# The first stage of an attention and convolution kernel: normalisations folded into the weights, projections as three float32r products

## The chip, the cores and the metric

The kernel runs on one NeuronCore of a Trainium2 chip. The metric is the device time of one execution in microseconds (us). Before the change three runs gave a median of 5332.25 us, from 5329.99 to 5335.01.

The names of the engines in what follows: PE is TensorE (PE for its matmuls, PEld for its weight loads), DVE is VectorE, ACT is ScalarE, POOL is GpSimd and SP is SyncE, which issues the DMAs here.

## The reference

The input is an image of 512 channels by 4096 pixels. Layer 0 is attention over the pixels, with 16 heads of 32 channels; layer 1 is a linear attention with depthwise convolutions and a batch norm. The change touches only the beginning of layer 0:

```python
qn = group_norm(x, gn_w, gn_b)     # 32 groups of 16 channels, affine per channel
vn = group_norm(qn, gn_w, gn_b)    # the same once more on its result
q = conv1x1(qn, wq, bq)            # 512 x 512 by 512 x 4096, plus a bias per channel
k = conv1x1(vn, wk, bk)
v = conv1x1(vn, wv, bv)
attn = softmax(q k^T / sqrt(32))   # per head, 4096 x 4096
out = conv1x1(attn v, wo, bo)
x = (out + x) / sqrt(2)            # then layer 1
```

A group norm with its affine part is a factor and a shift for each channel, `qn = a0*x + b0` and `vn = a1*qn + b1`, once the means and variances of the groups are known.

## The kernel before

`conv_seq` runs five stages, one after the other, each between barriers: `stage_qkv` (normalisations and the three projections), `stage_attention`, `stage_output`, `stage_linear`, `stage_project`. The first hands q and k to the second through DRAM, each as a high and a low float32r part (`high`, `low`), and v as rows by pixel in the tile `v_tok`, which stays in SBUF.

In `stage_qkv` the pixels lie in 8 chunks of 512 (`CHUNKS`, `BANK`), the channels as 4 blocks of 128 partitions (`KC`). In order of time:

- SP loads the whole image into `xs` with four DMAs of 2 MB, a block of channels each, then the channel parameters (`par`), the matrix that averages over a group (`gmean`), the bias of v for all partitions (`bv_rows`), and the weights of q, k and v.
- DVE takes the statistics of each 128 x 512 piece (L146), and turns them into the factors and shifts `aff` of both norms (`affine`, L154 to L173). This is a chain of operations on 128 x 4 numbers, with four small float32 matmuls of PE (L256, L258) and two square roots of ACT (L215) in it.
- DVE applies the first norm to `xs` in place (L185); PE's first matmul waits for its first four instructions. ACT applies the second norm chunk by chunk into `vn` (L221).
- PE then has for each chunk 12 output tiles of 128 x 512 (`TILES`): four of q, four of k, four of v. A tile is four float32 matmuls (L286), one for each block of channels; a float32 matmul is two records of a weight load and a matmul in the trace.
- ACT reads each tile of q and k with its bias into `high` as float32r (L241), and DVE the remainder into `low` (L200). DVE adds the bias to v (L206). SP stores `high` and `low` (L124).

The order is written out by hand, with semaphores. There are 8 PSUM banks; tile g goes to bank g % 8. At the first tile of a chunk PE waits until all reads of the chunk before have ended (`v_done`, L275). `stage_output` has a product in three float32r parts already: `w_hi*att_hi`, `w_lo*att_hi` (both L857) and `w_hi*att_lo` (L862), with 128 x 128 weights and 128 x 512 data.

Of the kernel before, what the change touches and what calls it, by code (L numbers as in the profile page):

```python
# [15 lines left out]
P = 128  # L16
C = 512
# [38 lines left out]
def stage_qkv(nc, x, chan, wqT, wkT, wvT, bv, group_mean, scr, v_tok):  # L56


    with ExitStack() as ctx:
# [6 lines left out]
        xs = sb("a_x", [P, KC, N])  # L66
        w = {r: sb(f"a_w{r}", [P, KC, C]) for r in "qkv"}
        par = sb("a_par", [P, KC, 4])
# [12 lines left out]
        vn = sb("a_vn", [P, 2, KC, BANK])  # L81
        high = sb("a_high", [P, 2, 4, BANK], F32R)
        low = sb("a_low", [P, 2, 4, BANK], F32R)
        ps = [ctx.enter_context(nc.psum_tensor(f"a_ps{i}", [P, BANK], F32)) for i in range(8)]

        x_in = [sem(f"a_x_in{k}") for k in range(KC)]
        par_in = sem("a_par_in")
        w_in = sem("a_w_in")
# [7 lines left out]
        qn_ready = sem("a_qn_ready")  # L96
        vn_ready = sem("a_vn_ready")
# [4 lines left out]
        stored = [sem(f"a_stored_{r}") for r in "qk"]  # L102


        TILES = 12
        block = ctx.enter_context(nc.Block())

        @block.sync
        def _(sp):
            for k in range(KC):  # L110
                sp.dma_start(xs[:, k, :], x[k * P:(k + 1) * P, :]).then_inc(x_in[k], 16)
            sp.dma_start(par[:], chan).then_inc(par_in, 16)
            sp.dma_start(gmean[:], group_mean).then_inc(par_in, 16)
            sp.dma_start(bv_rows[:], bv.partition_broadcast(P)).then_inc(par_in, 16)
            for r, src in (("q", wqT), ("k", wkT), ("v", wvT)):
                sp.dma_start(w[r][:], src.rearrange("(k p) o -> p k o", p=P)).then_inc(w_in, 16)
            with sp.Fori(0, CHUNKS // 2) as i:
                for b in range(2):
                    n = i * 2 + b
                    for r, (hi_d, lo_d) in enumerate(((scr.qh, scr.ql), (scr.kh, scr.kl))):  # L120

                        sp.wait_ge(low_done, done(n * 8 + 4 * r + 4))
                        for dst, src in ((hi_d, high), (lo_d, low)):
                            sp.dma_start(  # L124
                                dst.rearrange("(k p) n -> p k n", p=P)[:, :, bass.ds(n * BANK, BANK)],
                                src[:, r, :, :].bitcast(F32)).then_inc(stored[r], 16)
            for s in stored:
                sp.wait_ge(s, done(CHUNKS * 2 * 16))

        @block.vector  # L130
        def _(dve):
            for s in (low_done, v_done):
                dve.sem_inc(s, CREDIT)
# [9 lines left out]
            for k in range(KC):  # L143
                dve.wait_ge(x_in[k], 16)
                for j in range(CHUNKS):
                    last = dve.bn_stats(stats[:, k, j, :], xs[:, k, j * BANK:(j + 1) * BANK])  # L146
# [27 lines left out]

            link(affine(0))

# [4 lines left out]
            link(affine(1))  # L181
            dve.sem_inc(coef, 1)
            for at in (slice(0, BANK), slice(BANK, N)):
                for k in range(KC):
                    dve.tensor_scalar(xs[:, k, at], xs[:, k, at], aff[:, 0, 0, k:k + 1],  # L185
                                      aff[:, 0, 1, k:k + 1], ALU.mult, ALU.add).then_inc(qn_ready, 1)

            with dve.Fori(0, CHUNKS // 2) as i:
                for b in range(2):
                    n = i * 2 + b  # L190
                    for m in range(8):
                        r, t = m // 4, m % 4
                        g = b * TILES + m
                        dve.wait_ge(high_done, done(n * 8 + m + 1))
                        if t == 0:

                            dve.wait_ge(stored[r], done(n * 32))
                        bias = par[:, t, 2 + r:3 + r]

                        dve.scalar_tensor_tensor(low[:, r, t, :], ps[g % 8][:], bias,  # L200
                                                 high[:, r, t, :].bitcast(F32), ALU.add,
                                                 ALU.subtract).then_inc(low_done, 1)
                    for t in range(4):
                        g = b * TILES + 8 + t
                        dve.wait_ge(mm_done, done(n * TILES + 8 + t + 1))
                        dve.tensor_tensor(v_tok[:, n * 4 + t, :], ps[g % 8][:], bv_rows[:],  # L206
                                          ALU.add).then_inc(v_done, 1)

        @block.scalar
        def _(act):  # L210
            act.sem_inc(high_done, CREDIT)
            act.sem_inc(vn_ready, CREDIT)
# [4 lines left out]
            act.wait_ge(qn_ready, KC)  # L217

            def normalise(n, b):
                for k in range(KC):  # L220
                    last = act.activation(vn[:, b, k, :], xs[:, k, bass.ds(n * BANK, BANK)], ACT.Identity,  # L221
                                          bias=aff[:, 1, 1, k:k + 1], scale=aff[:, 1, 0, k:k + 1])
                last.then_inc(vn_ready, 1)

            def pair(i, final):
                for b in range(2):
                    n = i * 2 + b
                    if not (final and b == 1):
                        act.wait_ge(qn_ready, 2 * KC)

                        act.wait_ge(mm_done, done(n * TILES))
                        normalise(n + 1, 1 - b)
                    for m in range(8):
                        r, t = m // 4, m % 4
                        g = b * TILES + m
                        act.wait_ge(mm_done, done(n * TILES + m + 1))
                        if t == 0:

                            act.wait_ge(stored[r], done(n * 32))
                            act.wait_ge(low_done, done(n * 8))  # L240
                        act.activation(high[:, r, t, :], ps[g % 8][:], ACT.Identity,  # L241
                                       bias=par[:, t, 2 + r:3 + r]).then_inc(high_done, 1)

            normalise(0, 0)
            with act.Fori(0, CHUNKS // 2 - 1) as i:
                pair(i, False)
            pair(CHUNKS // 2 - 1, True)

        @block.tensor
        def _(pe):  # L250
            for s in (mm_done, *stored):
                pe.sem_inc(s, CREDIT)
# [6 lines left out]
            pe.wait_ge(qn_ready, KC)  # L259
            pe.wait_ge(w_in, 16 * 3)  # L260
            with pe.Fori(0, CHUNKS // 2) as i:
                for b in range(2):
                    n = i * 2 + b
                    for m in range(TILES):
                        g = b * TILES + m
                        if m == 0 and b == 1:
                            pe.wait_ge(qn_ready, 2 * KC)
                        if m == 0:

                            pe.wait_ge(v_done, done(n * 4))  # L270
# [1319 lines left out]
```

## Time and profile before

| | |
|---|---|
| median of three runs | 5332.25 us |
| the profiled execution | 5332.55 us, of which the span of its instructions 5330.8 us |
| PE busy | 5102.7 us, 96% of the span |
| DVE, ACT, POOL busy | 75%, 52%, 58% |
| first stage | from 0 to about 384 us |

The span is the time from the first instruction to the last; 1.75 us lie outside it. The chain that ended last covers only the last 4% of the span, all of it in the last stage, so that it says nothing of the first one. Since the stages stand one after the other with barriers between, the first stage is read by itself: what it takes off its own end, the later stages start earlier by.

### The profile page before, as it was taken

The numbers are of one execution on the slowest core, as the hardware profiler recorded it, in microseconds if no ns is written. First come the engines' busy times: TensorE is split into PE (matmuls) and PEld (weight loads), VectorE is DVE, ScalarE is ACT, GpSimd is POOL, SyncE is SP. The second block draws the span as 40 slices with busy tenths as digits, with TensorE's granted clock in tenths as the row PEclk, the third lists the DMA queues.
The fourth block names the chain that finished last, engine by engine and source line by source line (L and its number), as shares of the span: only waits on it lengthen the run. The fifth ranks groups of instructions, "written<-read, shape, count | busy, mean of one in ns | idle before, by whom it ended". The sixth has DMA issues, their size and how long they took to land. (4 is left out here: it accounts for less than half of the span.)

```text
span 5330.8 us, 97583 instructions
## 1 busy us (share of the span) xinstructions
PE 5102.7 (96%) x31976; PEld 2498.0 (47%) x31976; DVE 3992.7 (75%) x5122; ACT 2791.8 (52%) x5168; POOL 3101.9 (58%) x1336
## 2 busy tenths in 40 slices
PE   6989999999999999999999999999978999999887
PEld 3434444444444444444444444444436655555333
DVE  3228888888888888888888888888835887677533
ACT  1114666666666666666666666666651334433401
POOL 0005888888888888888888888888850000000000
PEclk9997999999999999999999999999979999999998
DMA  3230010010100000000101010011121000000254
GB/s 152 94 116 20 11 28 23 13 26 12 28 23 16 24 20 19 26 14 23 28 11 28 11 26 25 13 26 43 41 96 54 12 31 22 31 22 25 81 160 158
DMA packets 97275, 217.89 MB, mean 41 GB/s; under 512 B 12848, under 2 KB 22192, under 8 KB 93616
## 3 DMA queue, kind: packets, MB, share of 16 engines
q1 hardware_dynamic: 96816, 211.85, 12.5%
q8 instruction: 278, 4.55, 0.4%
q14 instruction: 181, 1.48, 0.1%
HBM read 131.07 MB, written 80.22 MB: 40 GB/s over the span
## 5 line engine op out<-in xcount | busy, mean ns | idle before, releaser
L703 DVE TENSOR_REDUCE b_mx<-b_pmax 128x1 f32<-128x512 f32 x4096 | 2518.6, 682 | 499.6 <-PE b_pmax L533 495.1
L669 ACT ACTIVATE b_prob<-b_pscore 128x512 f32<-128x512 f32 x4096 | 2183.7, 609 | 1233.4 <-PE b_pscore L548 1225.0
L514 POOL TENSOR_TENSOR b_sums<-b_sums,b_prob 128x1024 f32<-128x1024 f32 x1024 | 2444.7, 2387 | 441.4 <-DVE b_sums L722 306.4
L533 PE MATMUL b_pmax<-b_kst,b_qst 96*128 96x512 f32 x4096 | 1849.3, 455 | 35.4 <-DMA b_qst<-scratch_ql 15.0
L548 PE MATMUL b_pscore<-b_qst,b_kst 98*128 98x512 f32 x4096 | 1644.6, 402 | 19.5 <-ACT b_prob L669 9.7
L533 PEld LDWEIGHTS b_pmax<-b_kst,b_qst 96*128 96x128 f32 x4096 | 776.5, 190 | 1088.2 <-DVE b_mx L703 740.0
L561 PE MATMUL b_pout<-b_prob,b_vst 128*32 128x512 f32 x8192 | 994.0, 603 | 0.0
L508 POOL TENSOR_TENSOR b_sums<-b_prob 128x1024 f32<-128x1024 f32 x256 | 607.9, 2375 | 453.2 <-ACT b_prob L669 448.3
L548 PEld LDWEIGHTS b_pscore<-b_qst,b_kst 98*128 98x128 f32 x4096 | 778.4, 190 | 144.1 <-ACT b_prob L669 56.1
L1337 DVE SCALAR_TENSOR_TENSOR d_dsum<-d_ypad,d_dw,d_dsum 128x2048 f32<-128x2048 f32 x288 | 681.7, 2367 | 10.2
L722 DVE TENSOR_TENSOR b_sums<-b_prob 128x1024 f32<-128x1024 f32 x256 | 475.6, 1858 | 49.0 <-ACT b_prob L669 49.0
L1120 POOL TENSOR_TENSOR d_num_w<-d_vks,d_mask 128x128 f32<-128x128 f32 x8 | 5.6, 697 | 763.5 <-ACT d_vks L1298 763.5
L561 PEld LDWEIGHTS b_pout<-b_prob,b_vst 128*32 128x32 f32 x8192 | 214.8, 109 | 490.4 <-issue 351.3
L1148 PE MATMUL d_pmain<-v_tok,d_w 128*128 128x512 f32 x768 | 353.0, 603 | 17.6 <-DVE d_tv_x L1321 11.0
L1164 PE MATMUL d_pdw<-d_ypad,d_wtap 32*32 32x512 f32 x9600 | 313.1, 599 | 3.2 <-ACT d_piece_x L1262 2.4
L1256 ACT ACTIVATE d_piece_x<-d_pdw 32x512 f32<-32x512 f32 x192 | 112.8, 588 | 310.6 <-PE d_pdw L1164 308.0
L573 PE MATMUL b_pden<-b_sums,b_ones 128*1 128x512 f32 x2048 | 266.6, 592 | 1.1 <-POOL b_sums L514 1.1
L1164 PEld LDWEIGHTS d_pdw<-d_ypad,d_wtap 32*32 32x32 f32 x9600 | 214.7, 103 | 96.1 <-issue 18.4
L1444 PE MATMUL f_ps<-f_num,f_w 128*128 128x512 f32 x512 | 222.0, 597 | 35.4 <-DVE f_num L1489 35.4
L1148 PEld LDWEIGHTS d_pmain<-v_tok,d_w 128*128 128x128 f32 x768 | 139.3, 191 | 186.3 <-issue 176.2
L200 DVE SCALAR_TENSOR_TENSOR a_low<-a_ps,a_par,a_high 128x512 fp32r<-128x512 f32 x64 | 48.0, 751 | 182.9 <-ACT a_high L241 182.9
L1334 DVE TENSOR_SCALAR d_dsum<-d_ypad,d_dw 128x2048 f32<-128x2048 f32 x12 | 15.4, 1286 | 219.3 <-ACT d_piece_c L1249 219.3
(129 smaller groups left out, 2314.4 us busy)
## 6 DMA issues: line engine op xcount, KB each, us to landing
b_kst<-scratch_kh SPq DMA_DIRECT2D x32, 512.0 KB, 9.3
b_qst<-scratch_qh SPq DMA_DIRECT2D x128, 128.0 KB, 2.5
scratch_att<-b_outn SPq DMA_DIRECT2D x128, 128.0 KB
scratch_num<-d_num SPq DMA_DIRECT2D x64, 256.0 KB, 2.0
f_num<-scratch_num SPq DMA_DIRECT2D x8, 2048.0 KB, 10.1
f_rden<-scratch_rden SPq DMA_DIRECT2D x64, 256.0 KB, 9.4
a_x<-in_x SPq DMA_DIRECT2D x4, 2048.0 KB, 14.5
scratch_qh<-a_high SPq DMA_DIRECT2D x8, 1024.0 KB, 4.0
```

The costliest lines, as they stand in the source:

```text
L508: pool.tensor_tensor(a_, p[:, 0, :], p[:, 1, :], ALU.add).then_inc(pool_added, 1)
L514: pool.tensor_tensor(acc, acc, p[:, step, :], ALU.add).then_inc(pool_added, 1)
L533: pe.matmul(pmax[max_bank(place_of(u, m))][:], qst[0:SUMS, b, t * P:(t + 1) * P], kst[0:SUMS, par, j * BANK:(j + 1) * BANK], start=True, s ...
L548: pe.matmul(pscore[score_bank(hs)][:], kst[0:FULL, par, kt * P:(kt + 1) * P], qst[0:FULL, b, at], start=True, stop=True).then_inc(scored, 1)
L561: mm = pe.matmul(pout[row:row + HD, :], vst[:, par, kt, :], prob[:, kt % PBUF, half * BANK:(half + 1) * BANK], start=(pair == 0), stop=(pa ...
L573: mm = pe.matmul(pden[row:row + 1, :], ones[:], sums[:, o % 2, s, half * BANK:(half + 1) * BANK], start=(o == 0), stop=(o == OCTS - 1))
L669: act.activation(prob[:, kt % PBUF, half * BANK:(half + 1) * BANK], pscore[score_bank(hs)][:], ACT.Exp, scale=SCALE).then_inc(exped, 1)
L703: dve.tensor_reduce(mx[:, b, t, j:j + 1], pmax[max_bank(place_of(u, m))][:], AX.X, ALU.max).then_inc(max_read, 1)
L722: dve.tensor_tensor(sums[:, b, 1, :], prob[:, b * OCT + 4, :], prob[:, b * OCT + 5, :], ALU.add).then_inc(dve_added, 1)
L1148: mm = pe.matmul(pmain[:], w[:, b, k, :], x1[:, k, n * BANK:(n + 1) * BANK], start=(k == 0), stop=(k == KC - 1))
L1164: mm = pe.matmul(pdw[r][c * BLK:(c + 1) * BLK, :].rearrange("p (r c) -> p r c", c=IMG), wtap[rows, b, tap, :], ypad[rows, b, y:y + ROWS, d ...
L1337: add = dve.scalar_tensor_tensor(acc, src, dw[:, b, tap:tap + 1], acc, ALU.mult, ALU.add)
```

## The change

Three things change in `stage_qkv`; no other function does.

1. The image is not normalised any more. The factor of the norm goes into the weights (`a0*wq`, `a1*a0*wk`, `a1*a0*wv`), and the shift into the biases: PE multiplies the weights with the shift per channel, as 32 float32 matmuls of one column (L294) for q and k, and for v as four matmuls with the shift spread over 128 columns (L315).
2. Each float32 product becomes three float32r products: high weights by high x, high weights by low x, low weights by high x. ACT makes the high parts (`high_x`, `high_w`), DVE the low ones (`low_x`, `low_w`). A tile has 12 matmuls of 128 x 512 in place of four.
3. The image is loaded in eight DMAs of one chunk each, with rows of 2 KB, into the place of `v_tok`, where the chunk's values later go. The loops over chunks are written out, and a tile waits for the last reader of its own bank only.

The first piece shows PE at the beginning of its program, before: the four small matmuls of the norms, then the first projection of q (`a_x` by `a_wq`).

```order
L256 MATMUL a_ps<-a_mv,a_gmean 128x4
L258 MATMUL a_ps<-a_spread,a_gmean 128x4
L256 MATMUL a_ps<-a_mv,a_gmean 128x4
L258 MATMUL a_ps<-a_spread,a_gmean 128x4
L261 UNCONDITIONAL_BRANCH
L261 ISA
L275 ISA
L286 ISA
L286 MATMUL a_ps<-a_x,a_wq 128x512
```

The same place now:

```order
L286 MATMUL a_ps<-a_mv,a_gmean 128x4
L288 MATMUL a_ps<-a_spread,a_gmean 128x4
L286 MATMUL a_ps<-a_mv,a_gmean 128x4
L288 MATMUL a_ps<-a_spread,a_gmean 128x4
L294 MATMUL a_ps<-a_aff,a_wq 128x1 x16
L294 MATMUL a_ps<-a_aff,a_wk 128x1 x16
L332 MATMUL a_ps<-a_x_hi,a_w_hi_q 128x512 x4
L336 MATMUL a_ps<-a_x_lo,a_w_hi_q 128x512 x4
L340 MATMUL a_ps<-a_x_hi,a_w_lo_q 128x512 x4
```

The 32 matmuls of one column now stand between the norms and the first projection, and a tile's four matmuls have become twelve.

The second piece shows DVE after the last coefficient of the second norm, before: the normalisation of the image in place.

```order
L171 TENSOR_TENSOR a_aff<-a_rstd,a_par 128x4
L172 TENSOR_TENSOR a_tmp<-a_mean,a_aff 128x4
L173 TENSOR_TENSOR a_aff<-a_par,a_tmp 128x4
L185 TENSOR_SCALAR a_x<-a_x,a_aff 128x512 x4
L185 TENSOR_SCALAR a_x<-a_x,a_aff 128x3584 x4
```

The same place now; `a_bias` is what the one-column matmuls give, `a_wide` the shift spread out for v:

```order
L188 TENSOR_TENSOR a_aff<-a_par,a_tmp 128x4
L206 TENSOR_TENSOR a_tmp<-a_aff 128x4
L207 TENSOR_TENSOR a_aff<-a_aff,a_tmp 128x4
L208 TENSOR_TENSOR a_aff<-a_aff 128x4
L194 SCALAR_TENSOR_TENSOR a_w_lo_q<-a_wq,a_aff,a_w_hi_q 128x512 x4
L213 TENSOR_TENSOR a_bias<-a_ps,a_par 128x4 x2
L194 SCALAR_TENSOR_TENSOR a_w_lo_k<-a_wk,a_aff,a_w_hi_k 128x512 x4
L216 COPY a_wide<-a_aff 128x128 x4
L194 SCALAR_TENSOR_TENSOR a_w_lo_v<-a_wv,a_aff,a_w_hi_v 128x512 x4
L153 TENSOR_TENSOR a_x_lo<-v_tok,a_x_hi 128x2048
```

The passes over the image are gone; three more links of the chain, the low parts of the weights and the low part of the second chunk have come, and the low parts of k and v stand behind both biases.

The third piece shows ACT now at its beginning; before, there were the table load, the two square roots (L215) and then the first four `a_vn`.

```order
L248 ACT_TABLE_LOAD
L248 ACTIVATE a_x_hi<-v_tok 128x2048 x2
L260 ACT_TABLE_LOAD
L260 ACTIVATE a_sd<-a_var 128x4 x2
L253 ACTIVATE a_w_hi_q<-a_wq,a_aff 128x512 x4
L253 ACTIVATE a_w_hi_k<-a_wk,a_aff 128x512 x4
L253 ACTIVATE a_w_hi_v<-a_wv,a_aff 128x512 x4
L278 ACTIVATE a_high<-a_ps,a_bias 128x512 x8
```

A second table load, two high parts of the image and twelve high parts of weights stand ahead of the first read of a tile.

The core of the diff:

```diff
-            for k in range(KC):
-                sp.dma_start(xs[:, k, :], x[k * P:(k + 1) * P, :]).then_inc(x_in[k], 16)
+            for n in range(CHUNKS):
+                sp.dma_start(xs(n), x.rearrange("(k p) n -> p k n", p=P)[
+                    :, :, n * BANK:(n + 1) * BANK]).then_inc(x_in[n], 16)
...
+            def low_x(n):
+                dve.wait_ge(x_high, n + 1)
+                if n >= 2:
+                    dve.wait_ge(mm_done, (n - 1) * TILES)
+                dve.tensor_tensor(x_lo[:, n % 2, :, :], xs(n), x_hi[:, n % 2, :, :].bitcast(F32),
+                                  ALU.subtract).then_inc(x_low, 1)
...
+            low_w("q", 0)
+            for r in range(2):
+                dve.wait_ge(shift_mm, r + 1)
+                dve.tensor_tensor(bias[:, r, :], ps[6 + r][:, 0:KC], par[:, :, 2 + r], ALU.add).then_inc(bias_ready, 1)
+            low_w("k", 1)
...
+            for n in range(CHUNKS):
+                if 2 <= n + 1 < CHUNKS:
+                    high_x(n + 1)
+                for m in range(8):
...
-            with pe.Fori(0, CHUNKS // 2) as i:
...
-                        if m == 0:
-
-                            pe.wait_ge(v_done, done(n * 4))
...
+            pe.wait_ge(coef, 2)
+            for r, name in enumerate("qk"):
+                pe.wait_ge(w_in[name], 16)
+                for t in range(KC):
+                    for k in range(KC):
+                        mm = pe.matmul(ps[6 + r][:, t:t + 1], w[name][:, k, t * P:(t + 1) * P], aff[:, r, 1, k:k + 1],
+                                       start=(k == 0), stop=(k == KC - 1))
+                mm.then_inc(shift_mm, 1)
...
+                    if m >= 8:
+                        pe.wait_ge(low_done, n * 8 + m - 8 + 1)
+                    elif n and m < 4:
+                        pe.wait_ge(low_done, (n - 1) * 8 + m + 4 + 1)
+                    elif n:
+                        pe.wait_ge(v_done, (n - 1) * 4 + m - 4 + 1)
+                    elif m >= 6:
+                        pe.wait_ge(bias_ready, m - 6 + 1)
...
+                    for k in range(KC):
+                        pe.matmul(ps[g % 8][:], *operands(hi, x_hi, k), start=(k == 0), stop=False)
+                    if m == 0:
+                        pe.wait_ge(x_low, n + 1)
+                    for k in range(KC):
+                        pe.matmul(ps[g % 8][:], *operands(hi, x_lo, k), start=False, stop=False)
+                    if n == 0:
+                        pe.wait_ge(w_low, (r + 1) * KC)
+                    for k in range(KC):
+                        mm = pe.matmul(ps[g % 8][:], *operands(lo, x_hi, k), start=False, stop=(k == KC - 1))
+                    mm.then_inc(mm_done, 1)
```

## Rows read from the trace of the kernel before

**Rows 1.** Busy us in one stretch: length, PE, PEld, DVE, ACT, POOL, granted clock, DMA.

```profile
41.08:383.40 342.32, 334.68 (x768) 146.35 (x768) 77.20 (x99) 66.83 (x96) 0.00 (x0) 1.00 0.25 98
```

**Rows 2.** Instructions in order of time (start, us, engine), the first 42 us.

```profile
4.35 0.45 SPq L116 DMA_DIRECT2D a_wq<-in_wqT  x1
5.45 15.66 SPq L116 DMA_DIRECT2D a_wv<-in_wvT  x1
8.69 19.56 DVE L146 BATCH_NORM_STATS2 a_stats<-a_x 128x6 f32<-128x512 f32 x32 [8.69 <-DMA a_x<-in_x]
36.76 0.20 ACT L215 ACTIVATE a_sd<-a_var 128x4 f32<-128x4 f32 x1 [4.75 <-DVE a_var L163]
38.21 0.16 DVE L172 TENSOR_TENSOR a_tmp<-a_mean,a_aff 128x4 f32<-128x4 f32 x1
38.40 0.16 DVE L173 TENSOR_TENSOR a_aff<-a_par,a_tmp 128x4 f32<-128x4 f32 x1
41.08 1.22 PE L286 MATMUL a_ps<-a_x,a_wq 128*128 x1 [4.56 <-DVE a_x L185]
```

**Rows 3.** The same view, PE's weight loads of the first projections.

```profile
42.09 0.34 PEld L286 LDWEIGHTS a_ps<-a_x,a_wq 128*128 128x128 f32 x1 [0.52 <-issue]
42.95 0.34 PEld L286 LDWEIGHTS a_ps<-a_x,a_wq 128*128 128x128 f32 x1 [0.52 <-issue]
...
47.65 0.19 PEld L286 LDWEIGHTS a_ps<-a_x,a_wq 128*128 128x128 f32 x1 [0.24 <-issue]
48.08 0.19 PEld L286 LDWEIGHTS a_ps<-a_x,a_wq 128*128 128x128 f32 x1 [0.24 <-issue]
```

**Rows 4.** The same view, DVE's last reads of v tiles.

```profile
380.18 0.69 DVE L206 TENSOR_TENSOR v_tok<-a_ps,a_bv_rows 128x512 f32 x1 [2.73 <-PE a_ps L286]
383.61 0.69 DVE L206 TENSOR_TENSOR v_tok<-a_ps,a_bv_rows 128x512 f32 x1 [2.74 <-PE a_ps L286]
```

**Rows 5.** The same view, PE in `stage_output`, the three-part product.

```profile
3977.82 0.63 PE L857 MATMUL c_pout<-c_att_hi,c_w_lo 128*128 128x512 f32 x1
3978.24 0.63 PE L857 MATMUL c_pout<-c_att_hi,c_w_hi 128*128 128x512 f32 x1
...
4067.86 0.39 PE L857 MATMUL c_pout<-c_att_hi,c_w_hi 128*128 128x512 f32 x1
...
4073.35 0.39 PE L857 MATMUL c_pout<-c_att_hi,c_w_hi 128*128 128x512 f32 x1
```

**Rows 6.** Lines L256 and L857: durations in ns (least, median, most).

```profile
L256 PE MATMUL a_ps<-a_mv,a_gmean x4: 346/354/375, 29.6 to 34.7; 128*128 128x4 f32 x4
...
L857 PEld LDWEIGHTS c_pout<-c_att_hi,c_w_hi x128: 187/188/330, 3977.2 to 4077.2; 128*128 128x128 f32 x128
```

**Rows 7.** In order of time: PE's matmuls of few columns.

```profile
29.58 0.56 PE L256 MATMUL a_ps<-a_mv,a_gmean 128*128 128x4 f32 x2 [29.58 <-DVEq L156]
4199.65 1.05 PE L1208 MATMUL d_pvk<-d_tv_c,d_tk 128*128 128x129 f32 x8
```

**Rows 8.** Groups by line and shape: busy us, mean ns, idle before.

```profile
L200 DVE SCALAR_TENSOR_TENSOR a_low<-a_ps,a_par,a_high 128x512 fp32r<-128x512 f32 x64 | 48.0, 751 | 182.9 <-ACT a_high L241 182.9
L908 DVE TENSOR_TENSOR c_att_lo<-c_att,c_att_hi 128x2048 fp32r<-128x2048 f32 x8 | 18.3, 2283 | 7.3 <-ACT c_att_hi L889 7.3
L889 ACT ACTIVATE c_att_hi<-c_att 128x2048 fp32r<-128x2048 f32 x8 | 15.3, 1912 | 64.5 <-DVE c_att L902 64.5
L221 ACT ACTIVATE a_vn<-a_x,a_aff 128x512 f32<-128x512 f32 x8 | 5.9, 804 | 16.9 <-PE a_ps L286 13.1 <-DVE a_x L185 3.8
```

**Rows 9.** DMA issues: KB each, us from issue to landing (median).

```profile
scratch_kl<-a_low SPq DMA_DIRECT2D x8, 1024.0 KB, 6.1
c_odd<-scratch_att SPq DMA_DIRECT2D x8, 1024.0 KB, 8.0
a_wq<-in_wqT SPq DMA_DIRECT2D x1, 1024.0 KB, 23.8
a_wv<-in_wvT SPq DMA_DIRECT2D x1, 1024.0 KB, 28.0
```

More of the change, by code:

```diff
@@ L115, in _ @@
             for r, src in (("q", wqT), ("k", wkT), ("v", wvT)):
[L116 to L126, printed above, removed]
+                sp.dma_start(w[r][:], src.rearrange("(k p) o -> p k o", p=P)).then_inc(w_in[r], 16)
+            for n in range(CHUNKS):
+                for r, (hi_d, lo_d) in enumerate(((scr.qh, scr.ql), (scr.kh, scr.kl))):
+                    sp.wait_ge(low_done, n * 8 + 4 * r + 4)
+                    for dst, src in ((hi_d, high), (lo_d, low)):
+                        sp.dma_start(dst.rearrange("(k p) n -> p k n", p=P)[:, :, n * BANK:(n + 1) * BANK],
+                                     src[:, r, :, :].bitcast(F32)).then_inc(stored[r], 16)
             for s in stored:
[L128 removed]
+                sp.wait_ge(s, CHUNKS * 2 * 16)
         @block.vector
         def _(dve):
[L132 to L133 removed]
             links = 0
@@ L188, in _ @@
[L188 to L207, printed above, removed]
+            low_w("q", 0)
@@ new lines, in _ @@
+            for r in range(2):
[3 more added lines that the diff above has]
+            for k in range(KC):
+                last = dve.tensor_copy(wide[:, k, :], aff[:, 1, 1, k:k + 1].to_broadcast([P, P]))
+            last.then_inc(wide_ready, 1)
+            low_w("v", 1)
+            for n in range(CHUNKS):
+                if n + 1 < CHUNKS:
+                    low_x(n + 1)
+                for m in range(8):
+                    r, t = m // 4, m % 4
+                    dve.wait_ge(high_done, n * 8 + m + 1)
+                    if t == 0 and n:
+                        dve.wait_ge(stored[r], n * 32)
+                    dve.scalar_tensor_tensor(low[:, r, t, :], ps[(n * TILES + m) % 8][:], bias[:, r, t:t + 1],
+                                             high[:, r, t, :].bitcast(F32), ALU.add,
+                                             ALU.subtract).then_inc(low_done, 1)
+                if n == 0:
+                    dve.wait_ge(shift_mm, 3)
+                    link(dve.tensor_tensor(bv_rows[:], bv_rows[:], ps[4][:], ALU.add))
+                    dve.sem_inc(bias_ready, 1)
+                for t in range(4):
+                    g = n * TILES + 8 + t
+                    dve.wait_ge(mm_done, g + 1)
+                    dve.tensor_tensor(v_tok[:, n * 4 + t, :], ps[g % 8][:], bv_rows[:], ALU.add).then_inc(v_done, 1)
@@ L216, in _ @@
             act.wait_ge(coef, 1)
[L217 to L247, printed above, removed]
+            high_w("q", 0)
+            act.wait_ge(coef, 2)
+            high_w("k", 1)
+            high_w("v", 1)
+            for n in range(CHUNKS):
+                if 2 <= n + 1 < CHUNKS:
+                    high_x(n + 1)
+                for m in range(8):
+                    r, t = m // 4, m % 4
+                    act.wait_ge(mm_done, n * TILES + m + 1)
+                    if n == 0:
+                        act.wait_ge(bias_ready, r + 1)
+                    elif t == 0:
+                        act.wait_ge(stored[r], n * 32)
+                        act.wait_ge(low_done, n * 8)
+                    act.activation(high[:, r, t, :], ps[(n * TILES + m) % 8][:], ACT.Identity,
+                                   bias=bias[:, r, t:t + 1]).then_inc(high_done, 1)
         @block.tensor
         def _(pe):
-            for s in (mm_done, *stored):
-                pe.sem_inc(s, CREDIT)
             pe.wait_ge(par_in, 16 * 3)
```

114 lines of the change are left out of this document (72 added, 42 removed).

## The prediction

> **What bounds the kernel now.** I read the table by stretch first, since the five stages stand behind barriers and the change is in the first one alone. The reader is to see there that PE is busy for 334.68 of the 342.32 us between its first projection and the end of the stage, with DVE at 77.20 and ACT at 66.83 [rows 1]. So the stage is a run-up of 41.08 us and then PE's matmuls. The view in order of time gives the parts of both. In the run-up DVE is the bound: its statistics begin when the first 2 MB of the image have landed, and run without a gap for 19.56 us, 0.611 for each of 32 pieces; then comes the chain on small tiles up to 38.56, and the image is normalised before PE may start at 41.08 [rows 2]. PE's weight loads then lie 0.86 us apart at first and 0.43 from 47.65 on [rows 3]: half speed, the lower of the two clock levels (1.2 GHz), for the first 6 us after PE was nearly idle, then 2.4 GHz. (The stretch's granted clock is given as 1.00 throughout; the distances of the records are what I go by.) At full speed a tile of 8 records takes 3.43 us, as the distance of DVE's reads of the last two shows [rows 4].
>
> The 342.3 us thus split so: 96 tiles of 3.43 are 329.3; the slow beginning costs about 2.7 (seven distances from 42.09 to 47.65 take 5.56 for 3.0, and the first two records 1.01 for 0.86 [rows 2, 3]); the remaining 10.3 lie at the seven borders between chunks, 1.5 each, where PE waits until the last read of v has ended and starts anew.
>
> **The change part by part.**
>
> *Twelve float32r matmuls for four float32 ones.* The kernel has this product already, in its third stage: twelve matmuls of the same shapes per tile. There two tiles take from 4067.86 to 4073.35 [rows 5], so one takes 2.745 us, 0.229 a matmul. For 96 tiles: 96 x (3.43 - 2.745) = **-65.8 us**. Bounds: a float32 record of 0.43 is two passes over 512 columns, 0.214 each [rows 3], and no pass can be taken for faster than that: 1152 x 0.214 = 246.5, 17 us better. The other end, weight loads that don't lie beside matmuls, is a rival below. I take the third stage, because shape, type and order are the same; there weights and data change with each matmul as well.
>
> The Trainium skill has a rule that speaks against this ("TensorE: Matmul & The Clock Gate", Part 3, The mechanism): a weight load lies beside a running matmul only where the two use different row groups. All weights here fill all 128 rows, so by that rule every load would stand ahead of its matmul. The trace does not agree: a load takes 188 ns at the median [rows 6], and two matmuls of 0.214 with their loads do not fit into the 0.46 that they take [rows 5].
>
> *The borders between chunks.* A tile now waits for the reader of its own bank. Those are the tiles eight before it, 20 us old, so nothing is left to wait for: **-10.3 us**. What must be ready in time: the high part of the next chunk (1.912 us on ACT) and its low part (2.283 on DVE) [rows 8] are made one chunk, 33 us, ahead. DVE per chunk: 8 x 0.751 [rows 8], 4 x 0.69 [rows 4] and 2.28 are 11 of 33 us. If this cover went, a border would again cost up to the 1.5 it costs now.
>
> *The run-up, up to the coefficients.* The image comes in rows of 2 KB. The weights have the same shape of DMA: from wq's landing at 4.35 + 23.8 to wv's at 5.45 + 28.0 are 5.3 us for 2 MB, 2.65 for 1 MB [rows 2, 9]. If the first 2 MB are there at 8.69 now, the first chunk will be at about 6.0 and the eighth at 6.0 + 7 x 2.65 = 24.6. A chunk's statistics are 4 x 0.611 = 2.44. The low part of chunk 0 (2.28) stands among them behind chunk 2, so that DVE ends that at about 16.0, and five chunks later is at 28.2; the statistics end at 8.69 + 19.56 = 28.25 before. I take **0**. Bounds: nothing gains more than the 2.65 by which it starts earlier; a pair of 1 MB loads in the third stage needs 8.0 us [rows 9], and eight chunks at 4.0 would end the statistics about 8 us later. The second table load on ACT falls into the time in which ACT has nothing to do ahead of its square roots, the second of which comes at 36.76 [rows 2]. The chain itself stays, with three more links of 0.2 (the distance of L172 and L173): coefficients at 38.56 + 0.6 = 39.2 [rows 2]. Meanwhile ACT, free from 36.96, has made the high part of wq (4 pieces at no more than 0.80 [rows 8]: done at 40.2), and DVE the low part at about 42.
>
> *The one-column matmuls.* They are new on the path: nothing of PE's can pass them. 32 float32 matmuls are 64 records with a weight load each. The nearest row at low clock: two records of four columns take 0.56 us with 0.354 for one [rows 6, 7], so they lie 0.206 apart; 64 x 0.206 = 13.2. Bounds: eight records of 129 columns take 1.05 us at the high clock, 0.13 each [rows 7], which gives 8.4; 0.28 each (0.56 / 2) gives 17.9. I take the first, since PE was idle before. The first projection then starts at 39.2 + 13.2 = 52.4 in place of 41.08: **+11.3 us**. By a price that the same page has (section LDWEIGHTS: columns over 1.2 GHz, 107 ns for 128) the stream would take 6.8 us, and the sum below would be 6.4 better; no row shows such a stream by itself.
>
> *Behind it.* DVE waits with the low parts of k and v for both biases. From the end of the stream it needs 0.4 for them, 2.8 for k, 0.8 for the copies, 2.8 for v and 2.3 for the low part of chunk 1, 9 us together, while PE is at the fifth tile only after 11 us, which is when it wants k. So nothing waits there. If the four q tiles took less than 4 us, PE would.
>
> *The slow beginning* stays as it was: about 6 us at half speed, 14 matmuls at 0.42 [rows 5] for 0.23, 2.8: **+0.1**. *The shift of v*: four float32 matmuls of 512 columns, 8 x 0.43 = **+3.4 us**, once.
>
> *The end.* The last tile's read by DVE is as before. The last stores (up to 6.1 us [rows 9]) must end within the four v tiles of the last chunk, 11 us now, 13.7 before: hidden; if not, the stage ends some us later. SP has nothing else in its queue.
>
> **Sum:** -65.8 - 10.3 + 11.3 + 0.1 + 3.4 = -61.3. From the profiled execution's 5332.55 (0.3 above the median shown): 5271.2 us.
>
> **The rivals.**
>
> *Weight loads not hidden (slower).* Each matmul would need 0.188 for its load and 0.214 for itself [rows 3, 6], 0.40 in place of 0.229: 1152 x 0.173 = 199 us more, 5271 + 199 = 5470. It decides from 0.282 a matmul on, where the 61.3 are used up (61.3 / 1152 = 0.053 over 0.229). It is what the page's rule would do. Against it is the third stage, for it only that v's tiles have the image as weights, which the third stage hasn't. 4 in 100.
>
> *A longer run-up.* The image lands later by the full 8 us and the one-column matmuls take 17.9: -61.3 + 8 + 4.7 = -48.6, 5284. For it speaks that all loads share one queue, and that a shift record adds to one column at a time; against it that wq, wk and wv came at a steady 2.65. 13 in 100.
>
> *The one-column stream raises the clock.* Then 13.2 becomes about 10 and the 2.8 of the slow beginning go: -67, 5265; at 8.4 for the stream -69, 5263. PE's sequence is dense, but its array nearly empty. 20 in 100.
>
> *The pass rate of float32.* At 0.214 a matmul: -78, 5254. Against it all matmuls of float32r in the third stage. 6 in 100.
>
> **How the numbers follow.** The forecast has 56 in 100, with a range of its own from 5266 to 5277 (a border that stays at half its price is +5, a load rate a tenth lower +2). 1 in 100 is left for a loss that just cancels the gain. The range for 8 in 10 goes from 5257 to 5286: outside it are the slower rival, most of the case of 0.214 and the worst of the long run-ups. A measurement of this kernel can tell about 0.2% (10.7 us) from no change; all cases but the slower and the cancelling one gain more. So faster 0.95, same 0.01, slower 0.04.
>
> **What the profile will show.** The distance of PE's weight loads in the projections should be 0.229, with 2.75 us between DVE's reads of two v tiles; the first of them should start near 52, behind 64 records about 0.2 apart; no idle time of PE at the borders of chunks; statistics that end near 28; the stage's end near 322 in place of 384; all later stages as long as before. I am wrong if the distance is over 0.24 or under 0.22, if PE waits for a low part of weights or image, or if the first product starts after 58.

## The result and the profile after

| | before | after |
|---|---|---|
| median of four runs, us | 5331.12 (5323.89 to 5335.01) | 5286.82 (5285.61 to 5288.67) |
| profiled execution, us | 5332.55 | 5287.77 |
| its span, us | 5330.8 | 5285.8 |

The ratio of the times is 0.9917, with a 95% interval from 0.9903 to 0.9931. The kernel became 44.8 us faster by the profiled executions; forecast were 61.3. The median stands 0.8 us above the upper end of the range.

The first stage did what was forecast. The table by stretch, from the first projection to DVE's last read of a v tile, answers to [rows 1]; after the length come PE, PEld, DVE, ACT, POOL, the granted clock and the DMA.

```profile
52.94:319.61 266.67, 266.63 (x1161) 218.94 (x1161) 91.45 (x117) 55.66 (x70) 0.00 (x0) 1.00 0.34 126
```

PE is idle for 0.04 us, where 7.64 were idle before: the borders between chunks cost nothing now. Next, in order of time, DVE's run-up, the counterpart of [rows 2], with its last reads of v for [rows 4].

```profile
6.18 2.47 DVE L159 BATCH_NORM_STATS2 a_stats<-v_tok 128x6 f32<-128x512 f32 x4 [6.18 <-DMA v_tok<-in_x]
8.89 2.47 DVE L159 BATCH_NORM_STATS2 a_stats<-v_tok 128x6 f32<-128x512 f32 x4 [0.24 <-DMA v_tok<-in_x]
...
16.18 11.96 DVE L159 BATCH_NORM_STATS2 a_stats<-v_tok 128x6 f32<-128x512 f32 x20
28.18 1.06 DVE L164 BATCH_NORM_AGGREGATE a_mv<-a_stats 128x2 f32<-128x48 f32 x4
...
316.89 0.69 DVE L240 TENSOR_TENSOR v_tok<-a_ps,a_bv_rows 128x512 f32<-128x512 f32 x1 [2.03 <-PE a_ps L340]
319.61 0.69 DVE L240 TENSOR_TENSOR v_tok<-a_ps,a_bv_rows 128x512 f32<-128x512 f32 x1 [2.03 <-PE a_ps L340]
```

Chunks land 2.71 us apart, the statistics end at 28.14, and two v tiles lie 2.72 us apart. And PE in order of time, behind the coefficients:

```profile
39.27 6.98 PE L294 MATMUL a_ps<-a_aff,a_wq 128*128 128x1 f32 x32 [2.73 <-DVEq L209]
46.12 6.97 PE L294 MATMUL a_ps<-a_aff,a_wk 128*128 128x1 f32 x32
52.94 2.05 PE L332 MATMUL a_ps<-a_x_hi,a_w_hi_q 128*128 128x512 f32 x4
54.79 1.91 PE L336 MATMUL a_ps<-a_x_lo,a_w_hi_q 128*128 128x512 f32 x4
56.50 1.18 PE L340 MATMUL a_ps<-a_x_hi,a_w_lo_q 128*128 128x512 f32 x4
57.52 1.07 PE L332 MATMUL a_ps<-a_x_hi,a_w_hi_q 128*128 128x512 f32 x4
```

The 64 one-column records take 13.7 us, 0.214 each, and the first four matmuls of the projection that follow are 0.46 apart, the next tile's 0.227, where the third stage had let expect 0.229 [rows 5]. By these distances PE runs at half speed until 56.5, as by the loads of [rows 3] until 47.65; the granted clock of the stretch is again given as 1.00. DVE's last read starts at 319.61 in place of 383.61, so the stage is **64.0 us** shorter.

**The loss lies in the attention stage, which the change does not touch.** It works on 64 units (16 heads of 4 blocks of queries), eight to a turn. Each engine has a loop of its own over the turns; DVE's spans seven, so it jumps back six times. ACT copies one `b_outn` per unit. First the kernel before, then the one after, from the view of that tile (durations in ns, first and last start in us):

```profile
L639 ACT ACTIVATE b_outn<-b_pout x64: 597/605/606, 507.4 to 3941.6; 128x512 f32<-128x512 f32 x64
```

```profile
L693 ACT ACTIVATE b_outn<-b_pout x64: 597/605/606, 443.1 to 3896.5; 128x512 f32<-128x512 f32 x64
```

The first copy is 64.3 us earlier, the last 45.1: 3453.4 us between them for 3434.2, **+19.2**. From there to the end nothing more is lost. Taking the copies' starts one by one, a unit lasts 54.1 to 55.0 us in both kernels (the last one less), but the unit in which DVE jumps back lasted 58.3, 56.5, 56.9, 56.5, 56.6 and 56.5 before and 60.4, 60.2, 60.2, 59.8, 60.0 and 60.0 after: 19.3 us more in six borders.

One such border in order of time, DVE in the kernel before:

```profile
2193.31 0.69 DVE L703 TENSOR_REDUCE b_mx<-b_pmax 128x1 f32<-128x512 f32 x1 [0.74 <-PE b_pmax L533]
2196.30 4.28 DVE L703 TENSOR_REDUCE b_mx<-b_pmax 128x1 f32<-128x512 f32 x7 [2.31 <-PE b_pmax L533]
```

and the same in the kernel after:

```profile
2138.49 0.69 DVE L757 TENSOR_REDUCE b_mx<-b_pmax 128x1 f32<-128x512 f32 x1 [1.06 <-PE b_pmax L587]
2142.60 3.12 DVE L757 TENSOR_REDUCE b_mx<-b_pmax 128x1 f32<-128x512 f32 x5 [3.42 <-issue]
```

Between the two rows of each DVE jumps to the head of its loop. (In the first, PE is named as releaser, but the product, started at 2194.99 and 0.39 long, had been there for 0.9 us; what ended last was the jump, as in the second.) All six pauses are 2.3 to 2.6 us before and 3.4 to 3.7 after. PE, three products ahead, runs out of banks. Its rows at the border at 1258 after:

```profile
1258.55 0.49 PE L602 MATMUL b_pscore<-b_qst,b_kst 98*128 98x512 f32 x1 [1.24 <-issue]
...
1262.35 0.79 PE L587 MATMUL b_pmax<-b_kst,b_qst 96*128 96x512 f32 x1 [1.92 <-DVE b_mx L757]
1262.94 0.63 PE L602 MATMUL b_pscore<-b_qst,b_kst 98*128 98x512 f32 x1
1263.37 0.63 PE L587 MATMUL b_pmax<-b_kst,b_qst 96*128 96x512 f32 x1
```

PE pauses 1.24 us for its own jump and 1.92 for DVE, and from then on its matmuls lie 0.43 apart, twice the 0.23 of other times. The table by stretch shows why (the granted clock stands ahead of the DMA's two columns):

```profile
1259.00:1261.00 2.00, 1.43 (x7) 0.83 (x5) 0.00 (x0) 1.92 (x4) 2.00 (x1) 1.00 0.03 4
1261.00:1263.00 2.00, 0.65 (x2) 0.56 (x3) 1.40 (x3) 0.14 (x1) 1.97 (x2) 0.65 0.02 4
1263.00:1265.00 2.00, 2.00 (x6) 1.59 (x5) 1.84 (x4) 1.14 (x2) 0.61 (x1) 0.50 0.00 0
1265.00:1267.00 2.00, 2.00 (x11) 0.62 (x13) 1.27 (x2) 1.25 (x3) 1.87 (x1) 0.50 0.01 4
1267.00:1269.00 2.00, 2.00 (x16) 0.31 (x8) 0.00 (x0) 0.00 (x0) 1.83 (x2) 0.64 0.00 0
1269.00:1271.00 2.00, 2.00 (x12) 1.49 (x9) 1.40 (x3) 1.17 (x3) 1.03 (x1) 1.00 0.02 4
```

The clock goes to 0.50 (1.2 GHz) for some seven us at each of the six borders. Before, it did so at the first border alone, for 3.4 us; the same view of before, at the first border and at the one shown above:

```profile
884.00:892.00 8.00, 7.23 (x30) 2.88 (x31) 5.05 (x9) 2.93 (x6) 7.61 (x4) 0.79 0.00 1
2195.00:2203.00 8.00, 7.51 (x38) 3.93 (x37) 5.38 (x9) 5.31 (x10) 7.46 (x4) 1.00 0.01 3
```

What had to be found out was why a change of the first stage lengthens a pause of DVE in the second by 1.1 us.

### The profile page after: what moved, and what is told of

Its sections match the earlier page's. It is cut to its first block and busy times, and to the rows that moved or that the text cites. A ratio compares the mean times of both kernels' runs of the same rounds, so it can differ in the third digit from the quotient of the medians.

```text
span 5285.8 us, 98142 instructions
## 1 busy us (share of the span) xinstructions
PE 5059.5 (96%) x32432; PEld 2592.3 (49%) x32432; DVE 4005.8 (76%) x5144; ACT 2791.5 (53%) x5157; POOL 3101.3 (59%) x1336
## 5 line engine op out<-in xcount | busy, mean ns | idle before, releaser
L1391 DVE SCALAR_TENSOR_TENSOR d_dsum<-d_ypad,d_dw,d_dsum 128x2048 f32<-128x2048 f32 x288 | 681.7, 2367 | 10.2
L1498 PEld LDWEIGHTS f_ps<-f_num,f_w 128*128 128x128 f32 x512 | 98.0, 192 | 159.7 <-issue 159.7
```

The source lines that it names most:

```text
L1391: add = dve.scalar_tensor_tensor(acc, src, dw[:, b, tap:tap + 1], acc, ALU.mult, ALU.add)
L1498: mm = pe.matmul(ps[b * KC + t][:], w[:, m, t * P:(t + 1) * P], num[:, b, m, :], start=(m == 0), stop=(m == MS - 1))
```

## The experiments

"Border" below is the unit in which DVE jumps back, from the copies' starts. Ratios of e1 to e12 are to the kernel before on the same chip, with their 95% intervals; that of after is the one above. The runs lie on several chips, on which the median of the kernel before was 5329.57 to 5338.55 us, so a difference of two medians from different chips is uncertain by some us; the borders, from the traces, are not.

| | median us | ratio | DVE's pause, us | borders, us |
|---|---|---|---|---|
| before | 5331.12 | 1 | 2.3 to 2.6 | 56.5 to 56.9, one 58.3 |
| after | 5286.82 | 0.9917 [0.9903, 0.9931] | 3.4 to 3.7 | 59.8 to 60.4 |
| e1: after, DVE's loop written out | 5257.13 | 0.9860 [0.9841, 0.9879] | none | 54.3 to 55.8 |
| e2: after + 182 | 5270.23 | 0.9885 [0.9864, 0.9907] | 2.3 to 2.5 | 56.6, two 58.3 and 59.3 |
| e3: before + 74 | 5332.67 | 1.0002 [0.9992, 1.0012] | 2.3 to 2.6 | 56.8 to 59.3 |
| e4: after, late columns | 5280.82 | 0.9902 [0.9884, 0.9920] | 3.4 to 3.5 | 59.8 to 60.2 |
| e6: before, DVE's loop written out | 5320.67 | 0.9971 [0.9962, 0.9981] | none | 54.1 to 57.0 |
| e7: e4, three engines written out | 5246.86 | 0.9838 [0.9821, 0.9854] | none | 54.2 to 54.6 |
| e8: after + 16 | 5292.87 | 0.9931 [0.9914, 0.9947] | 4.5 to 5.0 | 60.3 to 61.9 |
| e9: before + 80 | 5334.32 | 1.0008 [0.9998, 1.0017] | 2.3 to 2.6 | 56.7 to 59.4 |
| e11: after + 1 | 5274.84 | 0.9886 [0.9869, 0.9902] | 2.3 to 2.6 | 56.7 to 59.4 |
| e12: before + 75 | 5349.63 | 1.0025 [1.0015, 1.0035] | 3.4 to 3.6 | 59.0 to 59.9 |

"+ 16" means 16 memsets of one element on DVE, at a place where it waits.

**e1: DVE's loop written out.**

```diff
-            with dve.Fori(0, TURNS - 1) as i:
+            for i in range(TURNS - 1):
                 turn(i, False)
```

> The changed kernel with VectorE's part of the attention loop written out (7 turns in a row instead of a loop). Theory A (VectorE's pause at its own loop-back, 3.4 to 3.7 us against 2.3 to 2.6 us before the change, makes TensorE wait 1.9 us at each of six borders and then run some 3.4 us at half clock): without a loop-back the rows 'b_mx <- issue' (21.2 us) and the 0.50 clock at 1262 us and the five like borders go, and the attention stage becomes about 19 us shorter or a little more: 5262 to 5269 us. Rival B (the clock falls at TensorE's own loop-back of 1.1 to 1.6 us, because of what engines do there, VectorE only follows): clock and time stay, 5284 to 5289 us. Rival C (7 times 1170 instructions in a row are fetched too slowly): VectorE falls behind within the turns, over 5290 us.

29.7 us less than after, more than expected. The pauses are gone, and with them every fall of the clock at a border. Five borders cost about 1 us over other units, for PE's own jump (e7, below, takes that away too); the first, where PE does not jump yet, costs nothing. (Written out, a turn has about 600 instructions and not 1170, as the loop's arithmetic on registers goes.) So DVE's jump makes the loss; B and C fall.

**e6: the same for the kernel before.**

> The kernel before with VectorE's part of the attention loop written out, as e1 did it to the changed kernel. Against e1 (5257 us) it shows what the new first stage is worth when no pause of VectorE follows. Theory A: the borders of before lose the 1.0 to 1.3 us each by which 56.5 us stand above e1's 55.3, and the 2.9 us of the one slow clock: 5320 to 5324 us, so that the new first stage is worth 61 to 66 us in this pair, as forecast. Rival F (writing the loop out helps through something else, as the tail of attention): 5300 to 5312 us.

5320.67, as theory A has it. One fall of the clock is left, 3.4 us at the last border (57.0 us), at a pause of 1.50 us for PE's own jump. Between e1 and e6, where no jump of DVE's disturbs, the medians differ by 63.5 us, but they come from two chips: the ratios differ by 0.0111, some 59 us, and their intervals leave 44 to 75. In the traces, the first copies lie **64.2 us** apart.

**e2 and e3: memsets that move DVE's loop.**

```diff
# e2, in DVE's loop over the tiles of a chunk, after the low part is written; e3 has 74 ahead of its first maxima
+                    for p in range(3 * (n * 8 + m), min(3 * (n * 8 + m + 1), 182)):
+                        dve.memset(pad[:, p:p + 1], 0.0)
```

> The changed kernel with 182 memsets of one element (0.06 us each) on VectorE, three behind each of 61 low-part writes of the first stage, where VectorE waits 2 us per tile. They move VectorE's attention loop from instruction 306 of its stream to 488, the same place modulo 256 as before the change (232). Theory A1 (the length of the pause depends on where the loop's head lies among blocks of 256 instructions): pause back to 2.3 to 2.6 us, TensorE waits 0.3 to 1.0 us, no half clock: about 5268 us (5264 to 5272). Rival A2 (the pause was lengthened by something else that the first stage leaves, as the moved loop of TensorE or the time at which engines arrive): pause 3.4 to 3.7 us as in the changed kernel, 5284 to 5290 us.

> The kernel before with 74 memsets of one element (0.06 us each, 4.5 us in all) on VectorE ahead of the first maxima of attention, where VectorE waits 5 us for TensorE. They move its attention loop from instruction 232 to 306, the place it has in the changed kernel; the first stage is the old one. Theory A1 (place in the stream): the pause becomes 3.4 to 3.7 us at all six borders, TensorE waits 1.9 us and falls to half clock: about 5350 us (5344 to 5354), up to 5 us of it from the memsets themselves if they don't hide. Rival A2 (something else of the new first stage): 5330 to 5336 us with pauses of 2.3 to 2.6 us.

These two contradict each other under A1. In e2 the pause is short again and 16.6 us are back, through nothing but the place of the loop in DVE's instruction stream; in e3 what I had counted as the changed kernel's place leaves the old kernel as it was.

**e5: loops of DVE alone, at chosen places.**

> The changed kernel with ten loops of 1170 instructions each (memsets of three elements, 0.06 us each, three turns) on VectorE ahead of its first statistics, with pads between them, so that the loops' heads lie at 232, 48, 252, 26, 56, 86, 116, 146, 176 and 232 modulo 256 of its stream; only the pauses between their turns are read. Theory A1 (the pause is set by the place of the loop's head among blocks of 256 instructions): about 2.3 to 2.6 us at 232, both times, and 3.4 to 3.7 us at 48 and at some of the others. Rival A3 (the place doesn't set it; what differs is what else goes on on the chip, or the distance to other engines' code): all ten within 0.3 us of each other. Rival A4 (chance from one loop to the next): the two heads at 232 differ as much as others.

Dense memsets make the fetching of instructions visible. Two loops of e5 around their jumps, in order of time, the heads at 232 and at 48:

```profile
91.23 1.55 DVE L163 MEMSET a_low<- 1x3 f32 x54 [0.32 <-issue]
95.77 2.51 DVE L163 MEMSET a_low<- 1x3 f32 x88 [2.99 <-issue]
98.62 3.63 DVE L163 MEMSET a_low<- 1x3 f32 x128 [0.34 <-issue]
...
176.63 0.52 DVE L163 MEMSET a_low<- 1x3 f32 x17 [3.01 <-issue]
179.11 3.63 DVE L163 MEMSET a_low<- 1x3 f32 x128 [1.96 <-issue]
```

A gap of 0.32 us stands every 128 instructions, so instructions come in blocks of 128. After a jump the first block takes about 3.0 us (2.96 to 3.27 in nine of the ten loops), wherever its head lies: A1 as I had put it (256, and 2.3 against 3.4) falls. The second block comes some 2.4 us after the first, and what the instructions left in the first don't cover of that is a second pause: 1.96 and 1.78 us with 17 memsets left, 1.55 and 1.75 with 24, 1.11 and 1.25 with 41, 0.75 and 0.95 with 53, the usual 0.34 from 70 on. One of the ten loops had a first pause of 3.50, at both of its jumps.

**e8 and e9: the borders of 128 tried in the kernel.** As e2 and e3, with 16 and 80.

> The changed kernel with 16 memsets of one element on VectorE in the first stage instead of e2's 182. By the small gaps of 0.3 us that e5 shows every 128 instructions, a border of the instruction stream lies 14 instructions behind the head of VectorE's attention loop in the changed kernel; 16 more put the head just behind that border, 126 ahead of the next. Theory A1' (the long pause comes where the loop's head has fewer than some 15 instructions left to such a border): pauses 2.3 to 2.6 us, 5264 to 5274 us. Rival A5 (it needs the place modulo 256 that before and e2 share): 3.4 to 3.7 us, 5284 to 5290 us.

> The kernel before with 80 memsets on VectorE ahead of attention where e3 had 74. In e3 the gap of 0.35 us after 41 of its memsets puts the next border 17 instructions behind the loop's head; six more leave 11. Theory A1': the old first stage now has the long pause too, 3.4 to 3.7 us at each border, then half clock, borders of some 60 us: 5346 to 5356 us. Rival A6 (the long pause needs something of the new first stage): as e3, pauses 2.3 to 2.5 us, 5328 to 5336 us.

Both expectations of A1' missed, and in opposite ways: e8's pause grew to 4.5 to 5.0 us, e9's did not grow. A head a few instructions ahead of a border does not lengthen the pause before the first maximum; I take it that the maxima in the first block, 0.6 us each, cover the second, which no run tests by itself.

**e10: head and end of the loop apart.**

> The changed kernel with sixteen loops of some 1220 instructions on VectorE ahead of its first statistics (short memsets, the last twenty of each turn 0.49 us long, three turns); only the pauses between turns are read. In the first seven the head stands 0, 1, 2, 3, 5, 9 and 15 instructions ahead of a border of 128 and the end is far from one; in the other nine the head is far from a border and the end 0, 1, 2, 3, 4, 6, 8, 11 and 15 instructions behind one. Theory B1 (the head: with next to nothing left ahead of the border a second fetch follows at once): pause 3.0 us, and 5 us or more at 0 and 1 ahead. Theory B2 (the end: a fetch that was begun at the border has to end before the loop's head can be fetched): 3.0 us, and 3.5 to 5.3 us where the end is one to some instructions behind a border, falling with the distance. Both can hold, in their own group of loops. Rival B3 (neither: what lengthens the pause in attention are the loops of other engines at the same time): all sixteen at 3.0 us, within 0.3 us.

Four loops of e10 around a jump, in order of time:

```profile
66.25 3.65 DVE L165 MEMSET a_low<- 1x3 f32 x128 [5.50 <-issue]
...
220.54 0.06 DVE L165 MEMSET a_low<- 1x3 f32 x1 [3.12 <-issue]
222.82 3.63 DVE L165 MEMSET a_low<- 1x3 f32 x128 [2.22 <-issue]
...
1315.04 1.84 DVE L165 MEMSET a_low<- 1x3 f32 x64 [2.96 <-issue]
...
1468.64 1.84 DVE L165 MEMSET a_low<- 1x3 f32 x64 [4.13 <-issue]
```

Each effect exists, at one place each. In the first loop a whole block of 128 follows the pause: its head is the last instruction of the block ahead, and two fetches stand one after the other, 5.50 and 5.38 us. In the other six of that group the first pause is 2.98 to 3.19. Of the nine ends, a single one lengthens the pause, to 4.13 and 4.08, with 2.93 to 3.19 in the others: the one whose jump is the first instruction behind a border. One instruction earlier or later it is gone. "Falling with the distance" was wrong.

DVE's records in the traces place the borders (counted from 1, each loop's repeats taken off). The first memset behind a gap is record 64, 192, 320 and so on, every 128, in e5, and record 192 in e3, e9 and e12; so a block begins at record 1472. The jump of the changed kernel is record 1472, the first of a block. That of the kernel before is 1397, and that of e3 1471, the last of its block: the loop had moved by 75 instructions, not by the 74 of e3. e8's head, record 319, is the last of a block, and behind it another 2.3 to 2.6 us pass before the first maximum. So one position of the borders explains both long pauses, and why e3 showed none.

The jump's own record says the same. In the view of the loop's line it starts 0.1 us behind the operation ahead of it in the kernel before:

```profile
L756 DVEq ALU_OP  x7: 40/40/40, 880.8 to 3504.4; - x7
L756 DVEq COMPARE_BRANCH  x7: 55/63/74, 880.9 to 3504.5; - x7
```

and 0.4 us in the kernel after:

```profile
L810 DVEq ALU_OP  x7: 40/40/40, 816.3 to 3459.5; - x7
L810 DVEq COMPARE_BRANCH  x7: 55/63/63, 816.7 to 3459.9; - x7
```

To two places it is 0.07 and 0.42 us: 0.42 in every run whose pause is 3.4 to 3.7 us and in e10's loop with 4.13, and 0.07 in all others.

The page's row of the queue that fetches DVE's instructions (packets, MB; in e1, where only DVE's program differs, it alone changes, to 140) agrees. Before:

```profile
q14 instruction: 181, 1.48, 0.1%
```

After:

```profile
q14 instruction: 188, 1.54, 0.1%
```

Seven packets more, of 8.2 KB each. e3, whose jump is still in the block before, has 182, and e12, with one instruction more, 188: six for the six jumps that are taken. e9 and e11 have 188 too, with the short pause, so reaching into one more block is not by itself what costs; the jump has to be the first in it.

**e11 and e12: one instruction more.** The changed kernel with one memset, the kernel before with 75 where e3 has 74.

```diff
# e11; e12 has range(75) ahead of its first maxima
+                    for p in range(3 * (n * 8 + m), min(3 * (n * 8 + m + 1), 1)):
+                        dve.memset(pad[:, p:p + 1], 0.0)
```

> The changed kernel with a single memset of one element (0.06 us) on VectorE in the first stage, which moves its attention loop by one instruction. Theory B2' (e10: only where the branch that ends the loop is itself the first instruction behind a border does the pause grow, by 1.1 us; one instruction earlier or later it does not): pauses 2.3 to 2.6 us instead of 3.4 to 3.7, borders of 56.5 to 59 us instead of 60.2: 5264 to 5276 us. Rival B4 (the long pause of the changed kernel has another reason, and e8 merely put the head onto a border): 5284 to 5290 us, pauses 3.4 to 3.7 us.

> The kernel before with 75 memsets ahead of attention, one more than e3 (5332.7 us) and five fewer than e9 (5334.3 us). By the border that e3's own memsets show, its loop now ends one instruction behind a border, as the changed kernel's does. Theory B2': the old first stage gets the long pause, 3.4 to 3.7 us at each border, TensorE waits 1.5 to 2.3 us, borders near 60 us: 5346 to 5356 us. Rival B4: as e3 and e9, 5328 to 5338 us.

Both came as B2' has it. A single memset of 0.06 us makes the changed kernel 12.0 us faster (13.8 in the six borders of the traces). One memset more than e3's makes the kernel before 17.0 slower than e3, and 15.3 slower than the kernel before on the same chip (16.2 in the six borders). DVE at a border of e11:

```profile
2136.01 0.69 DVE L760 TENSOR_REDUCE b_mx<-b_pmax 128x1 f32<-128x512 f32 x1 [0.74 <-PE b_pmax L590]
2139.20 4.28 DVE L760 TENSOR_REDUCE b_mx<-b_pmax 128x1 f32<-128x512 f32 x7 [2.50 <-PE b_pmax L590]
```

and of e12:

```profile
2205.09 3.12 DVE L704 TENSOR_REDUCE b_mx<-b_pmax 128x1 f32<-128x512 f32 x5 [3.41 <-issue]
2208.37 0.69 DVE L704 TENSOR_REDUCE b_mx<-b_pmax 128x1 f32<-128x512 f32 x1 [0.16 <-PE b_pmax L534]
```

So the pause can be taken from the changed kernel and given to the old one, each with its first stage as it was. That settles the cause.

**e4: the one-column matmuls later.**

```diff
# taken from ahead of the first projection; behind each of the first four tiles
# (DVE makes k's low part ahead of the two biases):
+                    if n == 0 and m < 4:
+                        for at in (2 * m, 2 * m + 1):
+                            sr, st = at // KC, at % KC
+                            for k in range(KC):
+                                mm = pe.matmul(ps[6 + sr][:, st:st + 1], w["qk"[sr]][:, k, st * P:(st + 1) * P],
+                                               aff[:, sr, 1, k:k + 1], start=(k == 0), stop=(k == KC - 1))
```

> The changed kernel with the 32 one-column matmuls of the q and k shifts moved from ahead of the first projection to behind its first four tiles, eight each; the instruction counts of every engine stay. Theory D (they cost 13.7 us at half clock only because nothing dense runs beside them): the first projection starts at about 41 us in place of 52.9, the 32 columns cost 0.11 us each at full clock or 0.21 at half, and the last value tile is read 6 to 9 us earlier (311 to 314 us): 5278 to 5281 us, attention unchanged. Rival E (the thin matmuls keep the clock low wherever they stand): the tiles among them run at half clock too, gain 0 to 3 us, 5284 to 5288 us.

6.0 us less than after, the least that theory D allowed. PE in order of time:

```profile
39.45 2.04 PE L327 MATMUL a_ps<-a_x_hi,a_w_hi_q 128*128 128x512 f32 x4 [3.03 <-ACT a_w_hi_q L253]
...
44.06 1.84 PE L341 MATMUL a_ps<-a_aff,a_wq 128*128 128x1 f32 x16
45.77 1.17 PE L327 MATMUL a_ps<-a_x_hi,a_w_hi_q 128*128 128x512 f32 x4
```

Sixteen of the thin records take 1.71 us, 0.107 each, half of the 0.214 that they take ahead of the first projection; the matmuls behind them lie 0.23 to 0.26 us apart, so the clock stays up among them, and E falls. The page that the prediction named, the Trainium skill's "TensorE: Matmul & The Clock Gate", gives a weight load as its columns over 1.2 GHz, 107 ns for 128 (section LDWEIGHTS): at full clock the run agrees.

**e7: the best of it.** e4, with `Fori` written out on DVE, PE and ACT alike.

> The changed kernel with the late one-column matmuls of e4 and the attention loop written out on VectorE, TensorE and ScalarE. Theory: e1's 5257 us, less the 6 to 7 us that the late matmuls gave, less TensorE's own loop-back (0.9 to 1.5 us at six borders, 6 us in all): 5242 to 5247 us. Rival G (straight code of TensorE is fetched no better than a loop, or the pauses hide other waits): 5249 to 5253 us.

5246.86 us, 40.0 less than the changed kernel, near the upper end of what was expected. All borders are gone: 54.2 to 54.6 us like any unit. It beats both kernels.

## Why the prediction was wrong

By its own steps:

- *Twelve float32r matmuls for four float32 ones*, forecast 2.745 us a tile: 2.72. **Right**, 2.4 us better over 96 tiles. The weight loads lie beside the matmuls, 0.227 us apart, for v's weights from the image too.
- *The borders between chunks*, -10.3: **right**, 0.04 us idle.
- *The run-up*: the coefficients come at 39.16, forecast 39.2. **Right**. Of the two bounds on the image, the good one held (2.71 us a chunk).
- *The one-column matmuls*, 13.2 us at half clock, first projection at 52.4: 13.7 and 52.94. **Right**. The rival that they raise the clock fell; among dense matmuls, in e4, they take half the time.
- *The slow beginning*, 2.8 us lost: the first tile takes 4.58 in place of 2.72, 1.9 lost. 0.9 too much.
- *The shift of v*, +3.4: eight records 0.43 apart, **right**.

That makes -64.0 against -61.3 for the stage; the first copies of e1 and e6, 64.2 us apart, bear it out. That these 2.7 us hid a part of the loss further on was luck.

- **The step that failed is the sum.** It carries the gain of the first stage to the end of the kernel unchanged, and the last part says "all later stages as long as before". The attention stage became 19.2 us longer. The runs show in its place: the new first stage has 75 instructions more on DVE, counted by its records up to its attention loop, and this put the jump at the loop's end onto the first instruction of a block. The pause grows by 1.1 us at each of six borders, and PE, which waits on it, falls to half clock each time. From the borders of e9 and e11, 59.1 to 59.4 us with a fall and 56.7 to 56.8 without one, at a like pause, a fall costs some 2.5 us; 1.1 and 2.5 are 3.6, and six borders 22. That is near the 19.3 measured, because the old kernel's first border had a fall too.

None of the rivals had this. It could not have been forecast from the rows that I read, but its size could have been bounded: the order of both kernels gives the shift of the loop, and the trace of before shows pauses of DVE at each jump that PE waits for. A range that let six borders move by 3 us either way would have held the time.

Two things stay open. With a short pause of DVE the clock fell at some borders and not at others (none of the last five before, four of them in e3, two in e11), at pauses of PE of about the same length, 1.8 to 2.2 us in sum, and once in e6 at 1.5; no run was made to tell what decides it. And of the 1.1 us that a jump costs as the first of its block, 0.35 lie ahead of it and the rest behind it; why, and why a jump that is the second costs nothing, was not taken further; e5's one pause of 3.50 us, in a loop that ends a few short instructions behind a border, belongs to this question.

## What to carry to other kernels

When code is added or removed ahead of a loop, look at the loop's jumps even if the loop itself is untouched: count its instructions, find the engine's pause at the jump and see who waits for it. Where an engine with a short loop-back sits on the path, writing the loop out can pay (a ratio of 0.9860 in place of 0.9917 here, 0.9971 for the kernel before), and until then a difference of two or three tenths of a per cent between two versions may be one instruction's place, as in e11 and e12. Thin work is cheapest among dense work: the same matmuls took half the time behind the first tiles.

## What the runs showed of the hardware

- Instructions of DVE come in blocks of 128 (gaps of 0.32 us in dense code, e5 and e10; fetches of 8.2 KB). The Trainium skill's "Runtime: NRT & Kernel Launch", Instruction fetch mechanics, says that a taken branch out of the window stalls for a fetch: the runs agree, with 3.0 us. It gives blocks of 256 instructions; for DVE here the measurement says 128.
- The pause at a jump is 3.0 us from the end of the last instruction where the engine waits for that one's result (2.3 to 2.6 in attention, where it doesn't); 4.1 where the jump is the first of its block, 5.4 to 5.5 where the target is the last of its own (e10).
- At the start of a kernel even straight code waited: in e5 and e10 most of the blocks of 128 instructions came 1.5 to 1.7 us late each until about 40 us, and 0.3 from then on.
- TensorE's granted clock went to half at borders where its pauses came to 1.5 to 4.9 us in sum, and stayed there for 3.4 to 10.2 us. Not every such pause did it: all of 0.9 to 1.5 us in e1, and five of 1.8 to 2.2 in the kernel before, left it at full clock.
